# Token lists of the expert slots: four semaphores, and every list issued ahead of the last two experts' weights

## The chip, the core and the metric

The kernel runs as one launch on one core of a Trainium2 chip. The metric is the device time of one execution in microseconds (us); the median of several runs is compared. The engines named below are PE (TensorE), DVE (VectorE), ACT (ScalarE), POOL (GpSimd) and SP (SyncE); SP computes nothing and issues transfers (DMAs). PEld is the loading of weights into PE, POOLq and SPq are the sequencers of POOL and SP.

## The reference, cut to what matters

One decoder layer over 16 sequences of 112 tokens (1792 tokens of width 512): latent self attention, cross attention on a context of 375 positions, and a mixture of experts. The change touches only the last part:

```python
logits = jnp.einsum('bsh,eh->bse', x, classifier_w)      # 12 choices: 8 experts, 4 that pass x through
probs = jax.nn.softmax(logits, axis=-1)
_, idx = jax.lax.top_k(probs + e_score_correction_bias, 2)
rw = jnp.take_along_axis(probs, idx, axis=-1) * 1.5
w_full = jnp.sum(one_hot(idx, 12) * rw[..., None], axis=-2)
act = silu(x @ gate_w[e].T) * (x @ up_w[e].T)            # inner width 256, for each of 8 experts
expert_out = act @ down_w[e].T
out = sum_e w_full[e] * expert_out[e] + x * sum(w_full[8:])
```

The layer returns its input plus `out`. The kernel computes each expert only for the tokens that chose it.

## The kernel before

**What comes ahead.** The phases run one after the other: latents and self attention, its output projection, cross attention, and `cross_output`, which projects, normalizes, routes, and writes to DRAM the normalized rows (`rows_n`), the running result (`rows_x`) and, for each expert, a list of the token numbers that chose it with their weights. There are two such tables (`tokens[0]` and `tokens[1]`); each entry is 8 bytes, a number and a weight. `cross_output` also fills `slot_expert` and `slot_list`: for each of NS = 35 slots of 128 tokens, which expert it is for and where its piece of the lists begins. The slots of expert 0 come first, then those of expert 1, and so on; slots that are left over belong to expert 7 and add to dump rows.

**The expert phase (`experts`, L2646).** One unit of work is one slot. Each engine runs its own instruction stream, and they meet through semaphores; an `Event` is a semaphore with a counting rule (`at(item, n)`), and `wait(engine, event, item, n)` waits for it.

- SP (L2717): for each slot it loads the slot's begin into a register (L2720), issues two DMAs of 128 entries each into `listed[0]` and `listed[1]` (L2722), and waits until both have landed (L2723), on one semaphore, `list_in`. After slot LEAD = 5 it also issues the weights of experts 6 and 7 (`experts_w.load`, L1584); experts 0 to 5 were loaded earlier (EARLY = 6). `load` waits for the preceding expert's landing before it issues (L1586). After the last slot SP waits for the last add (L2728) and copies `rows_x` to the output (L2729).
- DVE (L2896): `merge(s)` joins the two pieces of a slot's list into `list_i` (L2907, L2908); `gate(s)` multiplies the sigmoid, the gate and the up product (L2915, L2918). It merges slots 0 to 4 first; then step n is `gate(n)` followed by `merge(n + 5)`.
- POOL (L2732): `prepare(s)` copies the list to `row_i` (L2742) and issues an indirect DMA that gathers the 128 rows from `rows_n` into `xg` (L2745). `add(s)` issues an indirect DMA that adds the 128 result rows `yt` to `rows_x` (L2761). An add is issued only when the one before it has landed (L2759). The order is `prepare` 0 to 4, then `prepare(s + 5)`, `add(s)` by turns.
- PE (L2778): for unit n it transposes the rows of unit n + 1 (L2791), takes gate and up products in two halves (L2804), with the transposes of the gated unit n - 1 between them (L2814), and then the down product of unit n - 1 (L2823). It waits for the expert's weights by `w_in`, and its transposes at L2814 wait for `gate(n - 1)`.
- ACT (L2848): copies out of PSUM, sigmoids (L2865), and `yt`, the weighted result of a unit (L2881). There are four buffers each of `xg` and `yt`.

All engines run units 0 and 1 by hand, then a loop of four units a turn, then the last units by hand (`run_units`, L2703).

Of the kernel before, what the change touches and what calls it, by code (L numbers as in the profile page):

```python
# [27 lines left out]
E, TOTAL, INTER = 8, 12, 256  # L28
# [3 lines left out]
ST = P  # L32
# [29 lines left out]
def wait(eng, event, item, n=0):  # L62
    eng.wait_ge(event.sem, event.at(item, n))


def carry(eng, item, ticks):


    if not isinstance(item, int):
        eng.sem_inc(ticks, 1)  # L70
# [19 lines left out]
class Phase(ExitStack):  # L90
# [6 lines left out]
    def sb(self, name, shape, dt=F32):  # L97
        return self.enter_context(self.nc.sbuf_tensor(f"{self.name}_{name}", shape, dt))
# [13 lines left out]
    def ev(self, name, per, ahead=0, step=1):  # L112
        return Event(self.sem(name), per, ahead, step)
# [2532 lines left out]
def experts(nc, run, rows_n, rows_x, tokens, slots, experts_w, out):  # L2646
# [4 lines left out]
    NU = NS  # L2651
    AHEAD = 4
    LEAD = 5
    GW = KD * 2 * INTER
    WW = GW + KI * D
    ctx = Phase(nc, "ffn")
    with ctx:  # L2657
        sb = ctx.sb
        ev = ctx.ev
# [9 lines left out]
        listed = [sb(f"listed{c}", [P, NS, 2], I32) for c in range(2)]  # L2669
# [6 lines left out]
        ps_a = [ctx.bank(f"ps_a{i}", P, KI, P) for i in range(2)]  # L2676
        ps_y = [ctx.bank(f"ps_y{i}", P, D) for i in range(2)]
        id_ready = ctx.sem("id_ready")
        list_in = ev("lists_loaded", 2, step=16)
        merged = ev("lists_merged", 2)  # L2680
        ticks, act_ticks = ctx.sem("ticks"), ctx.sem("act_ticks")
        row_ready = ev("row_indices", 1)
# [20 lines left out]
        def run_units(eng, step):  # L2703


            step(0, 0)
            step(0, 1)
            with eng.Fori(0, LOOPS) as h:
                for i in range(2, 6):
                    step(h, i)  # L2710
            for i in range(4 * LOOPS + 2, NU + 1):
                step(0, i)

        def has(h, i):
            return not isinstance(h, int) or 0 <= i < NU

        @block.sync  # L2717
        def _(sp):
            for s in range(NS):
                at = sp.value_load(where_i[0:1, s:s + 1], min_val=0, max_val=DUMP - ST)  # L2720
                for c in range(2):
                    sp.dma_start(listed[c][:, s, :], tokens[c][bass.ds(at, ST), :]).then_inc(list_in.sem, 16)  # L2722
                sp.wait_ge(list_in.sem, list_in.at(s, 1))  # L2723
                if s == LEAD:
                    for e in range(experts_w.EARLY, E):
                        experts_w.load(sp, e)
            whole = lambda ap: ap.rearrange("(p n) d -> p (n d)", p=P)
            sp.wait_ge(put.sem, put.at(NU - 1))  # L2728
            sp.dma_start(whole(out), whole(rows_x[0:T, :])).then_inc(stored, 16)  # L2729
            sp.wait_ge(stored, 16)  # L2730

        @block.gpsimd  # L2732
        def _(pool):
            identity(pool, ident[:, :], id_ready)

            def prepare(h, i):

                s = h * 4 + i
                wait(pool, merged, s, 1)
                wait(pool, x_turned, s, -4)  # L2740
                carry(pool, h, ticks)
                pool.tensor_copy(row_i[i % 4][:, :], list_i[:, bass.ds(s, 1), 0]).then_inc(row_ready.sem, 1)  # L2742
                wait(pool, row_ready, s)
                carry(pool, h, ticks)
                pool.indirect_dma_start(xg[i % 4][:, :], None, rows_n,  # L2745
                                        bass.IndirectOffsetOnAxis(ap=row_i[i % 4][:, 0:1], axis=0))\
                    .then_inc(x_in[i % 4].sem, 16)

            def add(h, i):


                s = h * 4 + i
                pool.tensor_copy(spot_i[i % 2][:, :], list_i[:, bass.ds(s, 1), 0]).then_inc(spotted.sem, 1)
                wait(pool, spotted, s)
                carry(pool, h, ticks)
                wait(pool, y_out, s)
                carry(pool, h, ticks)
                if not isinstance(s, int) or s:
                    wait(pool, put, s, -1)  # L2759
                    pool.sem_inc(y_free.sem, 1)  # L2760
                pool.indirect_dma_start(rows_x, bass.IndirectOffsetOnAxis(ap=spot_i[i % 2][:, 0:1], axis=0),  # L2761
                                        yt[i % 4][:, :], None, compute_op=ALU.add).then_inc(put.sem, 16)

            for s in range(LEAD):
                prepare(0, s)
            for i in range(4):
                prepare(0, i + LEAD)
                add(0, i)
            with pool.Fori(1, (NS - LEAD) // 4) as h:
                for i in range(4):  # L2770
                    prepare(h, i + LEAD)
                    add(h, i)
            for s in range((NS - LEAD) // 4 * 4, NS):
                if s + LEAD < NS:
# [4 lines left out]
        def _(pe):  # L2779
# [37 lines left out]
            def project_down(h, i):  # L2817
# [4 lines left out]
                for k in range(KI):  # L2822
                    mm = pe.matmul(ps_y[i % 2][:, :], aT[i % 2][:, k, :], w[:, GW + k * D:GW + (k + 1) * D],  # L2823
                                   start=(k == 0), stop=(k == KI - 1))
# [71 lines left out]
        @block.vector  # L2896
        def _(dve):
            gated.open(dve)
            def merge(h, i):


                s = h * 4 + i
                a, b = (l[:, bass.ds(s, 1), :].rearrange("p o w -> p (o w)") for l in listed)
                m = list_i[:, bass.ds(s, 1), :].rearrange("p o w -> p (o w)")
                wait(dve, list_in, s, 1)
                carry(dve, h, ticks)
                dve.tensor_tensor(m[:, 0:1], a[:, 0:1], b[:, 0:1], ALU.min).then_inc(merged.sem, 1)  # L2907
                dve.tensor_tensor(m[:, 1:2].bitcast(F32), a[:, 1:2].bitcast(F32), b[:, 1:2].bitcast(F32), ALU.add).then_inc(merged.sem, 1)  # L2908

            def gate(h, i):  # L2910

                n = h * 4 + i
                d, g = sig[i % 2], ps_g[i % 2]
                wait(dve, sigmoid, n)
                dve.tensor_tensor(d[:, :], g[:, 0:INTER], d[:, :], ALU.mult).then_inc(silu.sem, 1)  # L2915
                wait(dve, silu, n)
                wait(dve, turned, n, -2)
                dve.tensor_tensor(a[i % 2][:, :], g[:, INTER:2 * INTER], d[:, :], ALU.mult).then_inc(gated.sem, 1)  # L2918

            def step(h, i):  # L2920
                if has(h, i):
                    gate(h, i)
                if has(h, i + LEAD):
                    merge(h, i + LEAD)

            for s in range(LEAD):
                merge(0, s)
            run_units(dve, step)
# [4 lines left out]
def build(nc, x, ctxT, pos_ctx, pos_x, pos_rows, inv_freq, q_proj, wq_rotT, wkvaT, kv_ln, kv_b, woT, xwqT, xwkT, xwvT,  # L2933
# [36 lines left out]
    with ExitStack() as ctx:  # L2970
        sb = lambda name, shape, dt=F32: ctx.enter_context(nc.sbuf_tensor(name, shape, dt))
        run = sb("tokens_of_expert", [P, E])
        slots = sb("slot_begin", [P, E]), sb("slot_expert", [P, NS + 1], I32), sb("slot_list", [P, NS + 1], I32)
        experts_w = ExpertWeights(nc, expert_w)
        keep = run, rows_n, rows_x, tokens, slots, experts_w
        with cross_out_w, experts_w.early:
            cross_output(nc, o2T, cross_out_w, x1, (clsT, bias), keep)
        with experts_w.whole:
            experts(nc, *keep, out_rows)
# [53 lines left out]
```

## Time and profile before

| | |
|---|---|
| median of 3 runs | 2272.19 us (2271.94 to 2272.79) |
| the profiled execution | 2275.31 us, its span 2273.6 us |
| granted TensorE clock over the span | 0.963 |
| the expert phase in the span | from about 2022 us to the end |
| PE, DVE, ACT, POOL busy over the span | 92%, 61%, 42%, 38% |

Times in the trace are counted from the start of the span. A row of a timeline has the start, the duration, the engine, the line of the kernel, the operation, the tile written and the tiles read, and in brackets the idle time before it and what ended that. The chain of waits is followed back from the last instruction to what released each step.

### The profile page before, as it was taken

The numbers are of one execution on the slowest core, as the hardware profiler recorded it, in microseconds if no ns is written. First come the engines' busy times: TensorE is split into PE (matmuls) and PEld (weight loads), VectorE is DVE, ScalarE is ACT, GpSimd is POOL, SyncE is SP. The second block draws the span as 40 slices with busy tenths as digits, with TensorE's granted clock in tenths as the row PEclk, the third lists the DMA queues.
The fourth block names the chain that finished last, engine by engine and source line by source line (L and its number), as shares of the span: only waits on it lengthen the run. The fifth ranks groups of instructions, "written<-read, shape, count | busy, mean of one in ns | idle before, by whom it ended". The sixth has DMA issues, their size and how long they took to land. (4 is left out here: it accounts for less than half of the span.)

```text
span 2273.6 us, 36855 instructions
## 1 busy us (share of the span) xinstructions
PE 2102.7 (92%) x10838; PEld 1694.3 (75%) x10839; DVE 1378.1 (61%) x3046; ACT 948.8 (42%) x2030; POOL 866.3 (38%) x977
## 2 busy tenths in 40 slices
PE   6899999996899998699999999999999699958995
PEld 5788888875777776488888888888888588834442
DVE  6455555566888886467777777776776555541110
ACT  4233333334333332365566565666655522212332
POOL 5100000002666666445344344344334155634552
PEclk9999999997999999799999999999999899969998
DMA  7212121136455445332322222222221275435554
GB/s 238 78 54 70 58 74 53 58 119 191 128 155 148 134 143 162 103 116 72 82 64 67 81 63 63 71 63 63 71 63 33 66 236 164 148 96 113 90 90 108
DMA packets 290939, 230.24 MB, mean 101 GB/s; under 512 B 150194, under 2 KB 257314, under 8 KB 288482
## 3 DMA queue, kind: packets, MB, share of 16 engines
q1 hardware_dynamic: 277122, 194.39, 29.1%
q0 software_dynamic: 8736, 18.39, 4.7%
q10 hardware_dynamic: 4992, 16.37, 2.1%
q8 instruction: 45, 0.74, 0.1%
q14 instruction: 44, 0.36, 0.1%
HBM read 140.30 MB, written 92.46 MB: 102 GB/s over the span
## 5 line engine op out<-in xcount | busy, mean ns | idle before, releaser
L2460 ACT ACTIVATE ca_prob<-ca_ps_s,ca_down,ca_scales 112x487 f32<-112x487 f32 x256 | 193.9, 758 | 243.2 <-DVE ca_down L2588 243.2
L2269 POOL TENSOR_TENSOR ca_k<-ca_k 125x512 f32<-125x512 f32 x64 | 82.8, 1294 | 326.5 <-DVE ca_k L2551 326.5
L2584 DVE TENSOR_REDUCE ca_top<-ca_ps_s 112x1 f32<-112x487 f32 x256 | 168.4, 658 | 42.6 <-PE ca_ps_s L77 42.5
L76 PE MATMUL out_ps_y<-out_w_lo,out_o_hi 128*128 128x512 f32 x448 | 178.7, 399 | 0.0
L645 POOL COPY sa_val<-lat_v 112x128 f32<-112x128 f32 (+1 forms) x64 | 19.4, 304 | 412.2 <-PE sa_ps_o L704 411.9
L75 PE MATMUL ca_ps_p<-ca_w_hi,ca_c_hi 128*125 128x512 f32 x384 | 157.2, 409 | 14.6 <-DVE ca_w_lo L2605 10.0
L75 PE MATMUL out_ps_y<-out_w_hi,out_o_hi 128*128 128x512 f32 x308 | 128.7, 418 | 38.2 <-DVE out_o_lo L1300 17.2
L2578 DVE TENSOR_TENSOR ca_pT_lo<-ca_ps_t,ca_pT_hi 125x448 fp32r<-125x448 f32 x256 | 152.7, 616 | 2.8 <-ACT ca_pT_hi L2468 2.8
L77 PE MATMUL ca_ps_p<-ca_w_hi,ca_c_lo 128*125 128x512 f32 x384 | 152.9, 398 | 0.0
L76 PE MATMUL ca_ps_p<-ca_w_lo,ca_c_hi 128*125 128x512 f32 x384 | 152.7, 398 | 0.0
L2359 PEld LDWEIGHTS ca_ps_t<-ca_ident,ca_prob 112*125 112x125 f32 x1024 | 132.2, 189 | 19.1 <-ACT ca_prob L2460 11.3
L2468 ACT ACTIVATE ca_pT_hi<-ca_ps_t 125x448 fp32r<-125x448 f32 x256 | 125.6, 545 | 48.9 <-PE ca_ps_t L2359 48.9
L2359 PE MATMUL ca_ps_t<-ca_ident,ca_prob 112*125 112x112 f32 x1024 | 133.7, 273 | 8.5 <-ACT ca_prob L2460 8.5
L2804 PE MATMUL ffn_ps_g<-expert_raw,ffn_xT 128*128 x280 | 136.1, 609 | 0.8 <-ACT ffn_xT L2859 0.8
L77 PE MATMUL out_ps_y<-out_w_hi,out_o_lo 128*128 128x512 f32 x308 | 123.1, 400 | 0.0
L75 PE MATMUL sa_ps_q<-x0T_hi,qf_hi 128*128 128x448 f32 (+1 forms) x256 | 111.0, 434 | 6.3 <-DMA sa_xl<-x0T_lo 6.3
L2271 POOL TENSOR_TENSOR ca_k_rstd<-ca_ssum,ca_minus_half 125x4 f32<-125x4 f32 x64 | 65.2, 1018 | 128.7 <-DVE ca_ssum L2561 128.2
L75 PE MATMUL ca_ps_s<-ca_kT_hi,ca_q_hi 128*112 128x488 f32 x256 | 108.6, 424 | 3.3 <-POOL ca_q_lo L2260 2.4
L1173 POOL TENSOR_TENSOR out_q<-out_q 128x512 f32<-128x512 f32 x56 | 72.0, 1285 | 90.7 <-DVE out_q L1332 90.7
L2915 DVE TENSOR_TENSOR ffn_sig<-ffn_ps_g,ffn_sig 128x256 f32<-128x256 f32 x35 | 14.9, 425 | 148.4 <-ACT ffn_sig L2865 148.4
L75 PE MATMUL ca_ps_o<-ca_pT_hi,ca_v_hi 125*128 125x448 f32 (+1 forms) x256 | 99.9, 390 | 0.9 <-DVE ca_pT_lo L2578 0.9
L75 PEld LDWEIGHTS out_ps_y<-out_w_hi,out_o_hi 128*128 128x128 f32 x308 | 59.6, 194 | 54.8 <-issue 22.8
(299 smaller groups left out, 6071.6 us busy)
## 6 DMA issues: line engine op xcount, KB each, us to landing
self_outT<-sa_ov SPq DMA_DIRECT2D x64, 224.0 KB, 2.4
out_o_raw<-self_outT SPq DMA_DIRECT2D x56, 256.0 KB, 2.9
cross_qT<-out_qt SPq DMA_DIRECT2D x56, 256.0 KB, 2.3
ca_q_raw<-cross_qT SPq DMA_DIRECT2D x64, 224.0 KB, 2.8
cross_outT<-ca_ov SPq DMA_DIRECT2D x64, 224.0 KB, 3.0
out_o_raw<-cross_outT SPq DMA_DIRECT2D x56, 256.0 KB, 4.0
expert_raw<-in_expert_w SPq DMA_DIRECT2D x8, 1536.0 KB
ca_c_first<-in_ctxT SPq DMA_DIRECT2D x15, 750.0 KB, 5.1
```

Of the source, the lines that this page charges most:

```text
L75: pe.matmul(out, a_hi, b_hi, start=start, stop=False)
L76: pe.matmul(out, a_hi, b_lo, start=False, stop=False)
L77: return pe.matmul(out, a_lo, b_hi, start=False, stop=stop)
L1173: pool.tensor_tensor(a, a, b, ALU.add).then_inc(q_added.sem, 1)
L2269: pool.tensor_tensor(k1[0:m, :], k1[0:m, :], k2[0:m, :], ALU.add).then_inc(k_added.sem, 1)
L2271: pool.tensor_tensor(k_rstd[0:m, :], ssum[0:m, :], minus_half[0:m, :], ALU.pow).then_inc(k_scaled.sem, 1)
L2359: mm = pe.transpose(ps_t[j % 2][0:CT, t, :], prob[j % 2][:, t * CT:(t + 1) * CT], ident[0:S, 0:S])
L2460: act.activation(prob[j % 2][:, 0:KV], ps_s[j % 2][:, 0:KV], ACT.Exp, bias=down[:, j:j + 1], scale=scales[par][:, n:n + 1], accum_out=tota ...
L2468: act.activation(pT_hi[0:CT, :, j, :], ps_t[j % 2][0:CT, :, :], ACT.Copy).then_inc(pT_hi_ready.sem, 1)
L2578: dve.tensor_tensor(pT_lo[0:CT, :, j, :], ps_t[j % 2][0:CT, :, :], pT_hi[0:CT, :, j, :], ALU.subtract).then_inc(pT_ready.sem, 1)
L2584: dve.tensor_reduce(top[:, j:j + 1], ps_s[j % 2][:, 0:KV], AX.X, ALU.max, negate=True).then_inc(topped.sem, 1)
L2804: mm = pe.matmul(ps_g[i % 2][:, :], xT[i % 2][:, k, :], w[:, k * 2 * INTER:(k + 1) * 2 * INTER], start=(k == 0), stop=(k == KD - 1))
```

## The change

The single semaphore `list_in` becomes four, one for every fourth slot. SP no longer waits for each slot's list before it goes to the next slot: from slot 4 on, it waits for the list four slots back before it issues. The weights of experts 6 and 7 are issued after all 35 slots' lists instead of after slot 5. DVE's `merge` waits on the semaphore of its slot.

```diff
+    RING = 4
-        list_in = ev("lists_loaded", 2, step=16)
+        list_in = [ev(f"lists_loaded{i}", 2, step=16) for i in range(RING)]
         def _(sp):
             for s in range(NS):
                 at = sp.value_load(where_i[0:1, s:s + 1], min_val=0, max_val=DUMP - ST)
+                if s >= RING:
+                    wait(sp, list_in[s % RING], s // RING - 1, 1)
                 for c in range(2):
-                    sp.dma_start(listed[c][:, s, :], tokens[c][bass.ds(at, ST), :]).then_inc(list_in.sem, 16)
-                sp.wait_ge(list_in.sem, list_in.at(s, 1))
-                if s == LEAD:
-                    for e in range(experts_w.EARLY, E):
-                        experts_w.load(sp, e)
+                    sp.dma_start(listed[c][:, s, :], tokens[c][bass.ds(at, ST), :]).then_inc(list_in[s % RING].sem, 16)
+            for e in range(experts_w.EARLY, E):
+                experts_w.load(sp, e)
             whole = lambda ap: ap.rearrange("(p n) d -> p (n d)", p=P)
...
-                wait(dve, list_in, s, 1)
+                wait(dve, list_in[i % RING], h + i // RING, 1)
```

## Rows read from the trace of the kernel before

**Rows 1.** Chain of waits, 2015 to 2080 us: start, duration, step.
```profile
2022.33 0.49 SPq L2720
...
2025.59 0.28 SPq L2720
...
2026.76 1.74 DMA ffn_listed<-tokens_of_experts
2028.51 0.27 SPq L2720
...
2032.91 2.88 DMA ffn_listed<-tokens_of_experts
...
2041.59 6.73 DMA expert_raw<-in_expert_w
...
2050.22 7.37 DMA ffn_listed<-tokens_of_experts
...
2057.81 0.44 DVE ffn_sig L2915
```

**Rows 2.** Timeline of PE in the expert phase.
```profile
2029.76 1.12 PE L2791 MATMUL ffn_ps_x<-ffn_ident,ffn_xg 128*128 128x128 f32 x4 [16.39 <-DMA ffn_xg<-x_normed,ffn_row_i]
...
2044.73 1.88 PE L2804 MATMUL ffn_ps_g<-expert_raw,ffn_xT 128*128 x4
...
2048.38 1.88 PE L2823 MATMUL ffn_ps_y<-expert_raw,ffn_aT 128*128 x4
2050.10 0.60 PE L2791 MATMUL ffn_ps_x<-ffn_ident,ffn_xg 128*128 128x128 f32 x4
...
2058.75 0.69 PE L2814 MATMUL ffn_ps_a<-ffn_ident,ffn_a 128*128 128x128 f32 x2 [6.33 <-DVE ffn_a L2918]
...
2069.51 1.88 PE L2823 MATMUL ffn_ps_y<-expert_raw,ffn_aT 128*128 x4
...
2238.00 1.88 PE L2823 MATMUL ffn_ps_y<-expert_raw,ffn_aT 128*128 x4
```

**Rows 3.** Busy time by stretch; PEclk is the granted clock.
```profile
2058.00:2066.00 8.00, 7.25 (x15) 3.57 (x16) 2.15 (x8) 1.08 (x4) 4.29 (x7) 0.58 0.49 98
2066.00:2095.00 29.00, 29.00 (x92) 14.16 (x91) 5.50 (x20) 10.11 (x26) 15.00 (x20) 1.00 0.54 82
```

**Rows 4.** Timeline of POOL: adds 0, 2, 12, 18, 28 and 34.
```profile
2046.01 1.64 POOL L2761 DMA_INDIRECT x<-ffn_yt,ffn_spot_i  x1 [2.50 <-ACT ffn_yt L2881]
...
2067.31 1.60 POOL L2761 DMA_INDIRECT x<-ffn_yt,ffn_spot_i  x1 [3.60 <-ACT ffn_yt L2881]
...
2125.96 1.60 POOL L2761 DMA_INDIRECT x<-ffn_yt,ffn_spot_i  x1 [2.03 <-DMA x<-ffn_yt,ffn_spot_i]
...
2160.43 1.60 POOL L2761 DMA_INDIRECT x<-ffn_yt,ffn_spot_i  x1 [1.91 <-DMA x<-ffn_yt,ffn_spot_i]
...
2218.63 1.60 POOL L2761 DMA_INDIRECT x<-ffn_yt,ffn_spot_i  x1 [2.63 <-DMA x<-ffn_yt,ffn_spot_i]
...
2253.74 1.56 POOL L2761 DMA_INDIRECT x<-ffn_yt,ffn_spot_i  x1 [4.02 <-DMA x<-ffn_yt,ffn_spot_i]
```

**Rows 5.** The list DMAs, all 35 slots: duration on SP, ns (min/median/max).
```profile
L2722 SPq DMA_DIRECT2D ffn_listed<-tokens_of_experts x70: 88/352/887, 2023.3 to 2162.6; - x70
```

**Rows 6.** Adds from issue to landing: all 35.
```profile
DMA to landing us min/median/max: 4.7/4.9/5.9
```

**Rows 7.** The same, of the one add issued in 2045 to 2050 us.
```profile
DMA to landing us min/median/max: 5.9/5.9/5.9
```

**Rows 8.** SP's waits, 2000 us to the end: total, times, longest.
```profile
SPq L2728 <- DMA x<-ffn_yt,ffn_spot_i: 95.7, 1, 95.7
SPq L2720 <- DMA ffn_listed<-tokens_of_experts: 62.0, 28, 6.5
```

**Rows 9.** Timeline of SP: the lists of slots 6 to 34.
```profile
2049.77 113.14 SPq L2722 DMA_DIRECT2D ffn_listed<-tokens_of_experts  x58
```

**Rows 10.** SP's waits, 2100 to 2112 us: total, times, longest.
```profile
SPq L2720 <- DMA ffn_listed<-tokens_of_experts: 6.8, 3, 3.2
```

## The prediction

> **What bounds the kernel now.** I read the chain of waits first, because PE's 92% over the span is a mean over phases that the change doesn't touch. In the expert phase the chain goes through SP's list loads, the weights of experts 6 and 7, one list again, then DVE and PE [rows 1]. SP is on the path there because it waits for each slot's list before it goes on, and because the two weight loads sit between slots 5 and 6. The weights of expert 6 are issued at 2041.59; those of expert 7 wait for their landing, 6.73 us, and go out behind it. The list of slot 6 is issued behind them, at 2050.22 with its second half, and lands 7.37 us later, where the list of slot 1 took 1.74 us. DVE stands in `merge(6)` until then, and `gate(2)` is behind it in DVE's stream, so its product starts at 2057.81 [rows 1].
>
> Second, PE's timeline, to see what that costs: PE idles 6.33 us ahead of the transposes of unit 2, released by `gate(2)` [rows 2]. The bracket names DVE; the cause is one step further back, a list. Third, the stretches: after the gap the granted clock is 0.58 over 2058 to 2066, partly at the lower level (1.2 GHz), and 1.00 behind that [rows 3]. So the gap costs more than its idle time. The whole of it: the down products of units 1 and 3 start at 2048.38 and 2069.51, 21.13 us apart; undisturbed, from unit 3 at 2069.51 to unit 32 at 2238.00, a unit takes 168.49 / 29 = 5.81 us, and two take 11.62. **The gap is worth 21.13 - 11.62 = 9.51 us on PE** (6.33 idle, about 3.2 of slow clock and refill) [rows 2].
>
> Fourth, POOL's timeline, since the end is not PE's: the output copy waits for the last add. From add 2 at 2067.31 to add 28 at 2218.63 the pitch is 151.32 / 26 = 5.82 us, PE's pitch; from there to add 34 it is 35.11 / 6 = 5.85, each released by the landing of the one before [rows 4]. PE and the chain of adds run almost level, so a shift of PE reaches the end only if the adds can take it too.
>
> **The change part by part.**
>
> *The list of slot 6 no longer lies behind the weights.* An SP slot without its wait costs, on slot 1, from 2025.59 to its second DMA at 2026.76, 1.17 us, and 0.35 us for that DMA's issue [rows 1, 5]: 1.52 us, against 2.92 to the next slot's load at 2028.51. Slot 6 is therefore issued by about 2022.33 + 7 x 1.52 = 2033.0. With the longest landing beside gathers that this early stretch shows, 2.88 us [rows 1], it is there at 2035.9, 8.8 us before unit 2 has its first product at 2044.73 [rows 2], and it is `gate(2)` that stands behind it. The stall of 9.51 us goes. Nothing takes its place on DVE: the merges after it need lists that are issued 1.52 us apart while units go by at 5.81.
>
> *The wait four slots back.* It is queued in front of slot s, after three further slots were issued, 3 x 1.52 = 4.56 us after the list was. Landing takes 1.74 in the quiet stretch; beside adds and gathers SP waited up to 3.2 us after issue [rows 10], and 62.0 us in 28 waits, 2.2 each [rows 8]. The largest, 6.5, is the one behind the weights, which now come later. So the wait costs nothing; behind it would stand only lists that are wanted far later. I price it at 0; at the other end, at 2.2 us beyond every fourth slot's cover, it is under 20 us of SP's time, which the next point shows to be covered too.
>
> *The weights moved past 29 slots.* All lists are out by 2022.33 + 35 x 1.52 = 2075.5. Experts 6 and 7 follow, 6.73 us each [rows 1]: landed at 2082.3 and about 2089.4. From the reference's own inputs I counted the tokens of experts 0 to 7: 512, 549, 215, 97, 318, 244, 316 and 168, which fill 4, 5, 2, 1, 3, 2, 3 and 2 slots; expert 6 begins with slot 17. With the gap gone, unit n's first product starts at 2044.73 + 5.81 (n - 2) [rows 2]: slot 17 at 2131.9. The weights have 49 us to spare. SP's wait for the last add, 95.7 us before [rows 8], covers the rest of its stream.
>
> *What the weights now lie beside.* Before, they lay beside gathers and add 0, which nobody was waiting for. Now they lie beside adds 5 to 7: add 2 moves to 2067.31 - 9.5 = 2057.8, so adds 5, 6 and 7 go out at about 2075.2, 2081.1 and 2086.9. The price stands in the trace: add 0, out at 2046.01 [rows 4] and beside the weights all its time, took 5.9 us [rows 7] where the median is 4.9 [rows 6]. Two and a half adds at 1.0 us make the chain of adds 2.5 us late. Some of this comes back: from add 12 to add 18 the adds, which a disturbance had put behind PE, took 34.47 / 6 = 5.745 us each [rows 4], 0.065 less than PE's 5.81. From add 8 to add 28 that is 20 x 0.065 = 1.3 us. Then 1.2 us remain. The bounds: 0, if all is recovered; 2.5, if nothing is; I take 1.2. PE doesn't notice: four `yt` buffers hold more than 2.5 us of lag.
>
> The Trainium skill, "DMA: Bandwidth & Descriptors", in "Queues, rings and completion order", says that each DMA engine goes round by packets between the queues that have work for it, so the weights and the adds would share turn by turn; a rival below takes that to its end.
>
> *The beginning.* The lists of slots 1 to 5 now crowd around the list of slot 0 and the first gather, which start PE at 2029.76 [rows 2]. An 8-byte list beside a gather took 2.88 instead of 1.74 [rows 1]: 1.14 us is the most I can find for this, 0 the least. I take 0, since the list of slot 0 is issued ahead of all others and in the kernel before a second list already ran beside the first gather. Four semaphores for one cost DVE the same number of waits.
>
> **The sum**, against the profiled execution's 2275.31 us: 9.5 gained, 1.2 given to the weights beside the adds, 8.3 us less: 2267.0. The median of the runs lies 3.1 us under that execution; from 2272.19 the forecast is **2263.9 us**. Its own range is 2262.7 (all recovered) to 2265.2 (nothing recovered, 2.5 lost).
>
> **The rivals.**
>
> *The weights cost the adds more.* If nothing is recovered and the crowded start takes its 1.14, the loss is 3.6 us: 2266.3; with the double price on one of the adds, 4.6: 2267.3. For it: adds, gathers and weights come together there. Against it: the one add that ran beside weights shows 1.0.
>
> *Turn by turn.* If the 16 engines gave the weights every second turn through the whole of an add, its 4.9 us would be 9.8, and 2.5 adds would lose 12.3 us, less 1.3 recovered, 11.0: 1.5 us slower than now, 2273.7. From a loss of 9.5 + 1.3 = 10.8 us in the adds, 4.3 an add, it turns the sign. Against it is the one add that ran so, with 5.9 [rows 7].
> That is what the rule of the Trainium skill (the page named above) would come to if bytes alone set an add's time; here the trace does not agree with that reading.
>
> *The weights come too late (slower).* If in spite of four slots in flight SP kept its old pace, 113.14 / 29 = 3.90 us a slot [rows 9], the lists would be out at 2158.8 and expert 6 in at 2165.6; PE would stand at slot 17 for 33.7 us, and the time would be 2263.9 + 33.7 = 2297.6. It begins to cost at (2131.9 - 6.73 - 2022.33) / 35 = 2.94 us a slot, and makes the kernel slower than before from 3.17. For it: the lists' landing is the greater part of that pace. Against it: landing would have to hold SP although 4.56 us of issuing lie between.
>
> *Nothing happens.* Another wait holds unit 2 or 3 until about 2058, for example a gather that POOL issues late; 2272.2. For it: POOL's order ties gathers to adds. Against it: PE's gap ends by `gate(2)`, and the rows of unit 4 had been gathered by then, since PE transposes them at 2050.10, before the gap [rows 2].
>
> **How the numbers follow.** About 0.2% (4.5 us) is what a measurement of this kernel can tell from no change. The forecast has 0.70, its costlier neighbour 0.17, both faster. Turn by turn 0.03 and nothing 0.06 lie within 0.2%. Weights too late 0.04 is slower. Faster 0.87, same 0.09, slower 0.04. The range reaches from the best bound, 2262.7, to the end of the costlier neighbour, 2267.3, and on both sides by 0.85 us, the spread of the three runs: 2261.8 to 2268.1.
>
> **What would show it.** Right: no idle time of PE between the products of units 2 and 3, and a granted clock of 1.00 from about 2042 on; slots' lists 1.5 us apart on SP, the last before 2080; the weights issued there, with adds of 5.5 to 6 us beside them and adds pitched below 5.81 after that; last add about 8 us earlier. Wrong: lists more than 2 us apart, adds of 7 us or more beside the weights, a later first transpose than 2029.8, or a new wait on PE, for a gather, or for `expert_raw` at slot 17.

## The result, and the profile after

The changed kernel takes 2265.54 us against 2272.07 (medians of 22 runs each, side by side): ratio 0.9974, 95% interval 0.9966 to 0.9981. It is faster by 6.5 us, inside the whole range of 2261.8 to 2268.1 and 1.6 us above the forecast of 2263.9. It lies 0.3 us outside the forecast's own range (2262.7 to 2265.2), in that of its costlier neighbour.

SP's timeline of the changed kernel comes first (start, duration from first to last, line, count). The lines are one further down than before; `expert_raw` is the weights of experts 6 and 7.

```profile
2025.80 57.95 SPq L2725 DMA_DIRECT2D ffn_listed<-tokens_of_experts  x70
2083.80 7.38 SPq L1587 DMA_DIRECT2D expert_raw<-in_expert_w  x2
2253.00 0.67 SPq L2730 DMA_DIRECT2D out<-x  x1
```

All 35 slots' lists are out in 57.95 us, 1.66 a slot, and the weights follow; before, the 58 DMAs of the last 29 slots alone took 113.14 [rows 9]. SP doesn't appear as waiting four slots back. I measure the expert phase from SP's load of the first slot's begin, 1.0 us ahead of the first list DMA, to the output copy: here 2253.00 - 2025.80 + 1.0 = 228.2 us; before, the copy went out at 2258.72, and 2258.72 - 2022.33 = 236.4.

PE's timeline answers to [rows 2]: first transposes, first product of unit 2, down product of unit 1, transposes of unit 2, down products of units 2 and 3.

```profile
2032.32 1.11 PE L2792 MATMUL ffn_ps_x<-ffn_ident,ffn_xg 128*128 128x128 f32 x4 [16.73 <-DMA ffn_xg<-x_normed,ffn_row_i]
...
2045.91 1.88 PE L2805 MATMUL ffn_ps_g<-expert_raw,ffn_xT 128*128 x4
...
2049.57 1.88 PE L2824 MATMUL ffn_ps_y<-expert_raw,ffn_aT 128*128 x4
...
2053.44 0.38 PE L2815 MATMUL ffn_ps_a<-ffn_ident,ffn_a 128*128 128x128 f32 x2
...
2055.38 1.88 PE L2824 MATMUL ffn_ps_y<-expert_raw,ffn_aT 128*128 x4
...
2061.19 1.88 PE L2824 MATMUL ffn_ps_y<-expert_raw,ffn_aT 128*128 x4
```

The row of L2815 has no bracket: there is no idle time before it. From the down product of unit 1 to that of unit 3 are 61.19 - 49.57 = 11.62 us, two undisturbed units, where it was 21.13. The stretches show the granted clock (the last figure but two) without a break, against 0.58 in [rows 3]; and in the third of them the DMA share (the last but one) is 0.88, while the weights run:

```profile
2042.00:2058.00 16.00, 16.00 (x52) 7.87 (x51) 3.28 (x12) 5.47 (x14) 7.23 (x10) 1.00 0.46 64
2058.00:2083.00 25.00, 25.00 (x79) 12.27 (x78) 4.28 (x16) 8.87 (x23) 11.98 (x16) 1.00 0.61 96
2083.00:2098.00 15.00, 15.00 (x47) 7.20 (x46) 3.09 (x12) 4.84 (x13) 6.01 (x8) 1.00 0.88 274
```

Then POOL's adds 5 to 8, 28 and 34, which answer to [rows 4]:

```profile
2077.45 1.60 POOL L2762 DMA_INDIRECT x<-ffn_yt,ffn_spot_i  x1 [1.95 <-DMA x<-ffn_yt,ffn_spot_i]
...
2083.16 1.60 POOL L2762 DMA_INDIRECT x<-ffn_yt,ffn_spot_i  x1 [1.90 <-DMA x<-ffn_yt,ffn_spot_i]
...
2092.58 1.60 POOL L2762 DMA_INDIRECT x<-ffn_yt,ffn_spot_i  x1 [5.59 <-DMA x<-ffn_yt,ffn_spot_i]
...
2100.02 1.60 POOL L2762 DMA_INDIRECT x<-ffn_yt,ffn_spot_i  x1 [3.62 <-DMA x<-ffn_yt,ffn_spot_i]
...
2213.97 1.60 POOL L2762 DMA_INDIRECT x<-ffn_yt,ffn_spot_i  x1 [2.55 <-DMA x<-ffn_yt,ffn_spot_i]
...
2248.23 1.56 POOL L2762 DMA_INDIRECT x<-ffn_yt,ffn_spot_i  x1 [3.87 <-DMA x<-ffn_yt,ffn_spot_i]
```

and ACT's copies of `yt` 6, 8 and 28, the results that adds 6, 8 and 28 carry. The brackets above name the landing of the preceding add as what the adds waited for:

```profile
2080.70 0.69 ACT L2882 ACTIVATE ffn_yt<-ffn_ps_y,ffn_portion 128x512 f32<-128x512 f32 x1 [1.41 <-issue]
...
2092.32 0.69 ACT L2882 ACTIVATE ffn_yt<-ffn_ps_y,ffn_portion 128x512 f32<-128x512 f32 x1 [1.41 <-PE ffn_ps_y L2824]
...
2208.52 0.69 ACT L2882 ACTIVATE ffn_yt<-ffn_ps_y,ffn_portion 128x512 f32<-128x512 f32 x1 [1.41 <-PE ffn_ps_y L2824]
```

I call the time from a unit's `yt` copy to its add the lag. It is 83.16 - 80.70 = 2.5 us at add 6 and 100.02 - 92.32 = 7.7 at add 8: beside the weights the chain of adds falls behind PE by 5.2 us. At add 28 it is still 213.97 - 208.52 = 5.45; in the kernel before it was 1.8 there. Adds 6 and 7 took, from issue to landing, where the median is 4.9 and add 0 of [rows 7] took 5.9:

```profile
DMA to landing us min/median/max: 8.6/8.6/8.6
...
DMA to landing us min/median/max: 6.6/6.6/6.6
```

So the gain on PE is there to the hundredth, and about a third of it is given back by the adds.

The profile's packets show how. The queue q0 carries POOL's gathers and adds, q1 SP's lists and weights; an expert's weights are 128 packets of 12 KB, an add's rows 128 of 2 KB. The rows of adds 2 to 5 began to move 2.2 us after issue. Add 6 was issued at 2083.16, but its first row moved at 2088.5, when 97 of the 128 packets of expert 6's weights had started. Between 2085.1 and 2088.4 only weights moved (queue, packets, MB, share of the engines' time):

```profile
q1 hardware_dynamic: 83, 1.02, 82.0%
```

Add 7, issued at 2092.58, had its first row at 2096.3, behind 127 of expert 7's 128. So these two adds did not take turns with the weights from the start: they stood behind most of them. In the kernel before, add 0 went out at 2046.01 [rows 4] and its rows began at 2048.2, again 2.2 us after issue: the last packet of expert 6's weights was over at 2047.8 and the first of expert 7's came at 2049.8. Between 2048.2 and 2049.4 only q0 moved anything:

```profile
q0 software_dynamic: 63, 0.12, 105.7%
```

Add 0 had met the pause between the two loads.

### The profile page after: what moved, and what is told of

It reads as the page before. It is cut to its first block and busy times, and to the rows that moved or that the text cites. A ratio compares the mean times of both kernels' runs of the same rounds, so it can differ in the third digit from the quotient of the medians.

```text
span 2267.6 us, 36839 instructions
## 1 busy us (share of the span) xinstructions
PE 2098.0 (93%) x10838; PEld 1692.1 (75%) x10839; DVE 1377.7 (61%) x3046; ACT 949.5 (42%) x2030; POOL 867.6 (38%) x977
```

## The experiments

**Theory A**: the 9.5 us came from a list queued behind the weights, so only the place of the weights matters, and in their new place the weights cost the adds some 3 us that stay to the end. The rivals: the four semaphores bring the gain (C), the place behind slot 5 stalls whatever the ring (B), the adds would have been late without the weights (D), the cost is bounded (F), or it is the depth of queued weights rather than their bytes (G). Ratios are against the kernel before, timed beside each; phases and lags are those of the one profile of each.

| kernel | median us | ratio (95%) | phase us | lag at add 28 |
|---|---|---|---|---|
| changed | 2265.54 | 0.9974 (0.9966 to 0.9981) | 228.2 | 5.4 |
| E1 ring, weights behind slot 5 | 2261.68 | 0.9955 (0.9941 to 0.9969) | 225.6 | 1.6 |
| E2 no ring, weights behind slot 11 | 2266.20 | 0.9974 (0.9963 to 0.9985) | 228.5 | 3.7 |
| E3 ring, no weights | 2263.38 | 0.9958 (0.9943 to 0.9973) | 224.8 | 1.6 |
| E4 no ring, no weights | 2261.81 | 0.9954 (0.9939 to 0.9969) | 226.7 | 1.6 |
| E5 changed, again | 2266.34 | 0.9979 (0.9969 to 0.9989) | 228.8 | 4.2 |
| E6 weights twice | 2269.06 | 0.9992 (0.9981 to 1.0003) | 232.8 | 8.2 |
| E7 weights in pieces | 2263.48 | 0.9964 (0.9951 to 0.9977) | 226.5 | 1.7 |
| E8 as E1, again | 2262.28 | 0.9967 (0.9956 to 0.9978) | 225.7 | 1.7 |

**E1, the ring alone.**

```diff
                     sp.dma_start(listed[c][:, s, :], tokens[c][bass.ds(at, ST), :]).then_inc(list_in[s % RING].sem, 16)
-            for e in range(experts_w.EARLY, E):
-                experts_w.load(sp, e)
+                if s == LEAD:
+                    for e in range(experts_w.EARLY, E):
+                        experts_w.load(sp, e)
```

> The four semaphores and the wait four slots back stay; the weights of experts 6 and 7 go back to their old place behind slot 5's lists. The expert phase, from SP's first load of a slot's begin to the issue of the output copy, took 236.39 us in the profile of the kernel before and 228.21 in that of the changed one. Theory A (the list behind the weights cost 9.5 us, and the weights beside adds 6 and 7 now cost the chain of adds about 3 that it doesn't get back): slots 0 to 5 are out after 9.4 us, both weights in after some 22.9, the list of slot 6 after 25.4, just when gate(2) needs it at 25.5; the stall is under 1 us and the weights are over before the adds start but for add 0, so the phase takes 225 to 226 us, about 3 less than the changed kernel; time against the kernel before 0.995. Theory B (the place behind slot 5 is what stalls, whatever the ring): stall and phase as before, 236, ratio 1.000.

Measured: 225.6 us, ratio 0.9955. Theory B falls. SP's timeline, and DVE around `merge(6)` and `gate(2)`:

```profile
2019.59 9.16 SPq L2725 DMA_DIRECT2D ffn_listed<-tokens_of_experts  x12
2028.80 8.94 SPq L1587 DMA_DIRECT2D expert_raw<-in_expert_w  x2
2038.48 47.83 SPq L2725 DMA_DIRECT2D ffn_listed<-tokens_of_experts  x58
2244.15 0.67 SPq L2731 DMA_DIRECT2D out<-x  x1
```

```profile
2045.21 0.16 DVE L2909 TENSOR_TENSOR ffn_list_i<-ffn_listed 128x1 int32<-128x1 int32 x1 [4.78 <-DMA ffn_listed<-tokens_of_experts]
...
2045.44 0.42 DVE L2917 TENSOR_TENSOR ffn_sig<-ffn_ps_g,ffn_sig 128x256 f32<-128x256 f32 x1
```

The list of slot 6 still lies behind the weights, and DVE waits 4.78 us for it. But six slots' lists now take 9.16 us to issue, not 16.88, so everything is early enough: the merge starts 0.23 us ahead of the product of `gate(2)`, and PE has no gap. So what counts is when the list of slot 6 comes, to which the ring and the place of the weights both add. The weights are over at 2044.2, before the rows of add 0, issued at 2042.37, begin to move at 2044.6, and no later add meets them.

**E2, the new place of the weights alone**, on the kernel before (later, behind slot 11):

```diff
-                if s == LEAD:
+                if s == 11:
                     for e in range(experts_w.EARLY, E):
                         experts_w.load(sp, e)
```

> The kernel before with one semaphore and the wait for every slot's lists, but the weights issued behind slot 11 instead of slot 5. Theory A (only the place of the weights matters): weights go out some 42 us into the phase, the list of slot 12 lands near 56, and is needed by then at the earliest, so the stall is 0 to 2 us; adds 3 to 5 run beside the weights; the phase takes 228 to 230 us, like the changed kernel, ratio 0.9975 to 0.998. Theory C (it is the wait for each slot's list that holds the units back, and the four semaphores bring the gain): 234 us or more, ratio above 0.999.

Measured: 228.5 us and 0.9974, as the changed kernel. With one semaphore and a wait for every slot's list, PE has no gap (11.62 us from the down product of unit 1 to that of unit 3), so theory C falls. The weights, issued at 2060.38, meet adds 3 and 4:

```profile
2061.10 1.59 POOL L2761 DMA_INDIRECT x<-ffn_yt,ffn_spot_i  x1 [2.53 <-DMA x<-ffn_yt,ffn_spot_i]
2069.11 1.58 POOL L2761 DMA_INDIRECT x<-ffn_yt,ffn_spot_i  x1 [4.20 <-DMA x<-ffn_yt,ffn_spot_i]
2076.37 1.60 POOL L2761 DMA_INDIRECT x<-ffn_yt,ffn_spot_i  x1 [3.45 <-PE ffn_ps_x L2791]
```

Pitches of 8.01 and 7.26 us instead of 5.81: 3.65 us late by two adds.

**E3 and E4, no weights in the phase**, with the ring and without. Experts 6 and 7 are not loaded and their slots compute with the weights of expert 5, so these two leave out part of the computation.

```diff
-        dve.tensor_copy(self.who_i[:, :], who[:, :])
+        dve.tensor_scalar(self.who_i[:, :], who[:, :], 5.0, None, ALU.min)
...
-            for e in range(experts_w.EARLY, E):
-                experts_w.load(sp, e)
```

> The changed kernel without loading experts 6 and 7: their slots compute with expert 5's weights, so their share of the output is left out of the reference's sense; nothing else is changed. Theory A: adds 6 and 7 land in about 4.9 us instead of 8.6 and 6.6, the chain of adds follows PE at its least distance, and the phase takes about 225 us, 3 less than the changed kernel; ratio 0.996. Theory D (the adds are late because of the dense lists, or would have been late anyway, and the weights beside them are made good by the end): phase 228, ratio 0.9974.

> The kernel before without loading experts 6 and 7 (their slots compute with expert 5's weights), with one semaphore and the wait for every slot's lists. Theory A: no list lies behind weights, so PE has no gap at unit 2, and the phase takes 225 to 227 us, as the same with the ring. Theory C (the wait for each slot's list costs by itself): a gap remains at the early units, and the phase takes 230 us or more.

Measured: 224.8 and 226.7 us, ratios 0.9958 and 0.9954. All of E3's adds between 2081 and 2110 us, where the changed kernel has its weights, land in

```profile
DMA to landing us min/median/max: 4.8/4.8/4.9
```

and the lag at add 28 is 1.6. So it is the weights that make the adds late (theory D falls), and without weights the ring brings nothing (C again): 0.9958 and 0.9954 can't be told apart. (The phases differ by 1.9 us, of which 1.3 is the granted clock, which came back 5.4 us after the first transposes in E3 and 8.1 in E4; more of that below.)

**E5 and E6, the changed kernel again, and with the weights twice.** E6 loads both experts once more ahead of the load that PE waits for:

```diff
+            for e in range(experts_w.EARLY, E):
+                sp.dma_start(raw[:, e, :], experts_w.src[e]).then_inc(pieces, 16)
+                sp.wait_ge(pieces, 16 * (e - experts_w.EARLY + 1))
             for e in range(experts_w.EARLY, E):
                 experts_w.load(sp, e)
```

> The changed kernel as it is, beside the others of this call. Theory A: ratio 0.9974 as at first; in its profile one or two adds of 6.5 us or more beside the weights, the adds some 5 us behind PE's results at add 28. In its first profile the granted clock came back 4.9 us after PE's first transposes, in that of the kernel before 7.7 us after, which made the first result 1.3 us earlier; if that is chance, the clock comes back anywhere from 5 to 8 us after, and the phase takes 228 to 229.5 us with it; if it belongs to the change, 4.9 again.

> The changed kernel with the weights of experts 6 and 7 loaded twice in a row after the lists, 28 us of weights beside the adds instead of 14. Theory A (each microsecond of weights delays the adds, of which part is recovered): the lag of the adds behind PE's results grows from 7.7 at its height to about 13, and is about 10 at add 28 instead of 5.4; the phase takes 232 to 233.5 us, ratio 0.9995. Theory F (only the first weights that meet the adds cost, or the lag is bounded): 228 to 229, ratio 0.9975.

Measured: E5 0.9979 and 228.8 us, the adds beside the weights at 7.7 and 6.2 us, the lag at add 28 at 4.2 where some 5 was expected. E6 0.9992 and 232.8 us; the weights now run from 2081.32 on (first pair) and from 2095.31 on (second), and the adds between 2081 and 2110 land in

```profile
DMA to landing us min/median/max: 6.1/7.1/8.4
```

The lag rises to 11.5 us at add 10 and is 8.2 at add 28: the second pair takes 4 to 4.5 us more from the phase, where the first took 3 to 4 (E3 against E5 and the first profile). F falls. The sizes were overestimated somewhat (13 and 10 were expected). Part of that lag went over to PE: its down products of units 12 and 14, at 2111.04 and 2124.17, are 13.13 us apart instead of 11.62. So at a lag of 11.5 us PE does notice and loses 1.5; in the changed kernel, at 7.7, it has no such gap.

**E7, the weights in eight pieces**, each issued when one more add has landed:

```diff
+                for q in range(4):
+                    n = (e - experts_w.EARLY) * 4 + q
+                    sp.wait_ge(put.sem, put.at(n + 5))
+                    if q == 3:
+                        sp.wait_ge(pieces, 48 * (e - experts_w.EARLY + 1))
+                    cols = slice(q * WW // 4, (q + 1) * WW // 4)
+                    sp.dma_start(raw[:, e, cols], experts_w.src[e][:, cols]).then_inc(w_in if q == 3 else pieces, 16)
```

> The changed kernel with each expert's weights in four pieces of 384 KB, each issued only when one more add (5 to 12) has landed, the last piece of an expert behind the three others' landing. Theory A (the bytes beside the adds are what costs): the same 3 MB cost the same 5 us, spread over eight adds, phase 227.5 to 229. Theory G (what costs is that the queue is filled with weights far ahead of an add; a small piece is over before the next add's rows move): the adds land in 5 to 5.5 us, and the phase takes 225 to 226.5 us, ratio 0.9955 to 0.996.

Measured: 226.5 us, ratio 0.9964. The pieces go out from 2080.26 to 2121 us, and the adds over that time hardly notice:

```profile
2081.09 1.60 POOL L2769 DMA_INDIRECT x<-ffn_yt,ffn_spot_i  x1 [1.88 <-DMA x<-ffn_yt,ffn_spot_i]
2087.10 1.60 POOL L2769 DMA_INDIRECT x<-ffn_yt,ffn_spot_i  x1 [2.20 <-DMA x<-ffn_yt,ffn_spot_i]
2092.83 1.60 POOL L2769 DMA_INDIRECT x<-ffn_yt,ffn_spot_i  x1 [1.91 <-DMA x<-ffn_yt,ffn_spot_i]
2098.57 1.60 POOL L2769 DMA_INDIRECT x<-ffn_yt,ffn_spot_i  x1 [1.91 <-DMA x<-ffn_yt,ffn_spot_i]
```

Pitches of 6.01, 5.73 and 5.74 us. The phase is at the end of what G expected, the ratio just above it. The same 3 MB, issued over the same stretch, cost nothing that lasts, so theory A's "bytes" is wrong in this: what costs is 1.5 MB queued in one go beside an add (G). The packets show why. The first piece moved from 2081.2 to 2083.4, while add 6, issued at 2081.09, was not yet moving; its first row came at 2083.3, 2.2 us after issue as if undisturbed. From 2083.6 to 2085.0 only the add's queue moves:

```profile
q0 software_dynamic: 83, 0.17, 78.4%
```

So a piece is all but over before the add's rows start. A piece is both small and issued just when an add has landed; these runs don't tell apart whether small pieces without that pacing would do.

**E8, E1 once more beside the changed kernel.**

> The four semaphores with the weights in their old place behind slot 5, a second time, beside the changed kernel on the same chip. Theory A: again about 3 us less than the changed kernel: ratio 0.995 to 0.9965 against 0.997 to 0.998 of the changed kernel.

Measured: 225.7 us, 0.9967 (just above what was expected), with E5 at 0.9979 beside it; the medians are 2262.28 and 2266.34. Twice the ring with the old place has the lower time, by 4 us each, though the intervals of the two overlap. With E7 it is the best of the versions that compute everything.

**E9 to E11, three more profiles** of the two kernels as they are.

> The kernel before as it is, for one more profile. The expert phase took 236.4 us in its first profile, 7.6 and 8.2 more than in two profiles of the changed kernel, while the timed runs put the gain at 4.8 to 6 us. If the first profile is typical, 236 to 237 again, and the difference to the timed runs lies outside the phase; if its stall happened to be long, 234 to 235.

> The kernel before once more: the same two expectations, 236 to 237 or 234 to 235 us for the phase.

> The changed kernel once more: 228 to 229 us for the phase as in its first two profiles, with 3.5 to 5.5 us of lag gained by the adds beside the weights.

Measured: the phase of the kernel before took 234.1 and 233.1 us, that of the changed one 227.3; the last two lie below what was expected of them. The first profile of before had the longest stall of the three. PE's gap in E9 and E10, against 6.33 in [rows 2]:

```profile
2055.31 0.69 PE L2814 MATMUL ffn_ps_a<-ffn_ident,ffn_a 128*128 128x128 f32 x2 [5.81 <-DVE ffn_a L2918]
```

```profile
2054.90 0.69 PE L2814 MATMUL ffn_ps_a<-ffn_ident,ffn_a 128*128 128x128 f32 x2 [4.95 <-DVE ffn_a L2918]
```

From the down product of unit 1 to that of unit 3 it was 19.27 and 18.80 us, so the whole gap, slow clock included, was worth 7.7 and 7.2 us there, not 9.5. With three profiles of each the phase went from 234.5 to 228.1 us on average, 6.4 less. The medians of the timed runs differ by 6.5 us in the first comparison and by 4.9 in E5's.

## Where the prediction was right and where not, point by point

*The stall.* Right in cause and place: the list behind the weights, then DVE, then PE. E2 and E4 show that its removal needs no ring. Its size was read rightly from the one profile given, 9.5 us, but that profile was at the long end: 7.2, 7.7 and 9.5 in three, 8.1 on average.

*The wait four slots back costs nothing.* Right: SP shows no such wait in the first profile. The slot's cost, 1.52 us forecast, was 1.66 with a few long issues (up to 1.67 us), so the weights went out 59.0 us into the phase instead of 53.2. Expert 6 was in by 2091.2, and slot 17's first product came at 2045.91 + 15 x 5.81 = 2133.1.

*The weights beside the adds.* Here a term was mis-sized, "Two and a half adds at 1.0 us make the chain of adds 2.5 us late". It was two adds, and 5.2 us in the first profile, 4.0 in E5, 3.6 in E11. The price came from add 0, taken to run "beside the weights all its time". That reading failed: its rows moved in the pause between the two loads, and its extra 1.0 us was no price of weights, since add 0 took 6.0 us in the changed kernel and in E4, with no weights beside it. Adds 6 and 7 met freshly issued loads of 1.5 MB, and their rows waited behind most of each. The prediction had itself named adds of 7 us or more as a sign of being wrong; one of 8.6 came. The recovery was mis-sized too, the other way: 7.7 to 5.45 us from add 8 to add 28, 2.3 instead of 1.3 (2.9 in E5). What stays at the last add, against the kernel before, is 2.6 us on the average of three profiles of each, instead of 1.2.

The Trainium skill, "DMA: Bandwidth & Descriptors", "Queues, rings and completion order", says that each DMA engine changes between the queues at packet boundaries. The rival built on it, every second turn through the whole of an add, would have made 4.9 us into 9.8; the trace has 8.6 for one add and 6.6 for the next, between that and my 5.9. But the turns themselves don't show: while 1.02 MB of weights moved, none of add 6's rows did. How many of the profile's records make one packet of that rule no run here shows. The cost was nearer to the rival's than to mine for another reason, a wait behind the load, and E7 shows that small paced pieces avoid it.

*The beginning.* PE's first transposes come 7.5 us after SP's first load, before 7.4: 0 was right. In that first profile the first `yt` was 1.3 us earlier all the same, because the granted clock rose to its upper level (2.4 GHz) 4.9 us after the first transposes instead of 7.7. E5, the same kernel, had 7.8, and E11 5.4. Among eight profiles with the ring the clock came back early in four (the first profile, E3, E6, E11), among five without it in none. In exactly these four the granted clock had dropped once more well ahead of the phase: it is 0.66 to 0.74 over 1830 to 1835 us there and 1.00 in the other nine. That stretch lies in `cross_output`, none of whose code is changed, and the four begin the phase 3.5 us later on average. So the early return goes with that drop, and the 1.3 us are no gain of the whole kernel; why the drop came only in kernels with the ring is open.

*The sum.* Forecast 9.5 - 1.2 = 8.3; three profiles of each kernel give 8.1 for the gap, 2.6 lost by the adds and 0.8 from the clock and the start, 6.3 of the 6.4 seen in the phase. The step that failed is the price of the weights beside the adds, 2.6 us at the end instead of 1.2, and the size of the stall came from one execution. Both errors made the forecast too low; that the time still fell into the range is owed to the place that its costlier neighbour had there, not to a right price.

## What to carry to other kernels

When a large load is moved out of one chain's way, list what it lies beside in its new place, and price it by a row in which the same two transfers truly meet, with the large one freshly queued (the packets of the two queues show whether they do); better, put it where no chain is running yet, as E1 does, or cut it into pieces paced by the chain, as E7 does. A gap in one profile is one draw: the stall here was worth 7 to 9.5 us in three profiles of the same kernel. A change with two parts is worth separating, since here the ring alone (E1) and another place for the weights alone (E2) each did at least as much as both do together.

## What the runs showed of the hardware that was not expected

A 256 KB row-adding DMA took 8.6 and 6.6 us, instead of 4.9, beside 1.5 MB loads issued from another queue: its first row moved 5.4 and 3.8 us after issue, when three quarters or more of the load had started, instead of 2.2. This is shown for adds: in E1 a gather's rows moved beside weights from 2041.4 on. With 384 KB pieces, each issued as an add landed, the pitch of the first four adds stayed within 0.2 us of PE's 5.81. One list DMA of 1 KB had an issue of 0.35 us on SP (the median, [rows 5]) and with its partner a pitch of 1.66 us a slot, with no wait for landing visible in the changed kernel while four slots were in flight.
